# Block transposes instead of TensorE transposes in a routed feed-forward part, and a new order of steps in the batches ahead of it

**Profile.** One profiled execution on the slowest core, in us unless ns is written; L12 is line 12 of the kernel. 1 busy time (PEld: TensorE's weight loads), 2 busy tenths in 40 slices (PEclk: granted clock), 3 DMA queues, 4 the chain that ended last, 5 costly groups with the idle time before them and its releaser, 6 DMA issues.

```text
span 344.9 us, 4230 instructions
## 1 busy us (share of the span) xinstructions
PE 296.9 (86%) x1336; PEld 219.1 (64%) x1336; DVE 186.5 (54%) x448; ACT 122.0 (35%) x224; POOL 75.7 (22%) x91
## 2 busy tenths in 40 slices
PE   0281978999797989799997999999999999999980
PEld 0161857879686968688884575555755556776660
DVE  5989889889998989848450222222223222222220
ACT  5135653857386637512202212212212212212110
POOL 5825000000000000002772012304233332212211
PEclk9995898999999999969999999999999999999997
DMA  8999940000000000699336931374633332311121
GB/s 247 434 353 362 428 192 0 0 2 30 0 0 0 30 1 0 216 387 356 112 109 150 398 80 31 57 249 73 234 46 48 47 49 44 47 15 17 15 30 15
DMA packets 14993, 42.30 MB, mean 123 GB/s; under 512 B 1664, under 2 KB 12160, under 8 KB 13184
## 3 DMA queue, kind: packets, MB, share of 16 engines
q1 hardware_dynamic: 10032, 28.80, 22.9%
q0 software_dynamic: 4800, 13.14, 15.9%
q10 hardware_dynamic: 144, 0.14, 0.3%
HBM read 32.96 MB, written 9.12 MB: 122 GB/s over the span
## 4 chain that ended last, share of the span: by engine, by line
PE 49%; DVE 24%; issue 9%; POOL 8%; ACT 6%; DMA 2%; DVEq 0%; ACTq 0%; SPq 0%; POOLq 0%
PE ps L1225 30%; PE ps L1226 8%; POOL slots L464 4%; DVE sb_weights L741 4%; DVE sb_weights L744 4%; PE ps L1251 3%; PE ps L1133 2%; DVE sb_weights L753 2%; PE ps L1144 1%; DVE sb_gate_times_tanh L817 1%; PE ps L1095 1%; PE ps L1219 1%; DVE sb_weights L774 1%; DVE sb_weights L758 1%; ACT L549 1%
## 5 line engine op out<-in xcount | busy, mean ns | idle before, releaser
L1133 PE MATMUL ps<-sb_x_t,sb_weights 128*128 128x256 f32 x320 | 72.3, 383 | 7.1 <-DVE sb_shared_act L823 7.1
L1225 PE MATMUL ps<-sb_weights,sb_slot_x_t 128*128 x192 | 71.6, 522 | 0.8 <-ACT sb_slot_x_t L679 0.7
L1133 PEld LDWEIGHTS ps<-sb_x_t,sb_weights 128*128 128x128 f32 x320 | 60.7, 192 | 16.7 <-DVE sb_shared_act L823 8.7
L1056 DVE TENSOR_TENSOR sb_shared_act<-sb_shared_act,ps 128x640 f32<-128x640 f32 x20 | 16.4, 821 | 86.4 <-PE ps L1225 69.3
L478 POOL DMA_INDIRECT out<-sb_weighted,sb_slot_token_idx x24 | 37.4, 1557 | 104.2 <-DVE sb_slot_token_idx L1072 56.2
L1225 PEld LDWEIGHTS ps<-sb_weights,sb_slot_x_t 128*128 128x128 f32 x192 | 35.3, 190 | 32.6 <-issue 31.8
L464 POOL DMA_INDIRECT slots<-sb_x_rows,sb_slot_idx x16 | 15.8, 985 | 133.2 <-DVE sb_slot_idx L994 128.6
L1144 PE MATMUL ps<-sb_weights,sb_shared_act 128*128 128x256 f32 x160 | 39.2, 400 | 4.2 <-DVE sb_shared_act L823 4.2
L1225 PE MATMUL ps<-sb_weights,sb_shared_act 128*128 x160 | 37.7, 382 | 0.9 <-ACT sb_shared_act L675 0.9
L1144 PEld LDWEIGHTS ps<-sb_weights,sb_shared_act 128*128 128x128 f32 x160 | 31.3, 199 | 10.8 <-DVE sb_shared_act L823 6.6
L675 ACT COPY sb_shared_act<-ps 128x640 f32<-128x640 f32 x20 | 13.8, 692 | 62.0 <-PE ps L1251 62.0
(11 more groups left out here) (188 smaller groups left out, 372.4 us busy)
## 6 DMA issues: line engine op xcount, KB each, us to landing
sb_weights<-wall SPq DMA_DIRECT2D x10, 1920.0 KB, 14.2
slots<-sb_zero_row SPq DMA_DIRECT2D x1, 2600.0 KB, 24.5
sb_slot_rows<-slots SPq DMA_DIRECT2D x20, 130.0 KB, 2.2
out<-sb_base_rows SPq DMA_DIRECT2D x4, 256.0 KB, 2.1
sb_weights<-fT SPq DMA_DIRECT2D x1, 768.0 KB, 5.5
sb_weights<-xT SPq DMA_DIRECT2D x1, 768.0 KB, 7.0
out<-sb_weighted,sb_slot_token_idx POOLq DMA_INDIRECT x24, 3.8
sb_weights<-fT SPq DMA_DIRECT2D x1, 256.0 KB, 3.6
```

Of the source, the lines that this page charges most:

```text
L1056: v.tensor_tensor(GA, SG, psGU[p][:, I:2 * I], ALU.mult).then_inc(s_ga_done, 1)
L1133: last = mm(PS[:, c % 4, g * T:(g + 1) * T], WE[:, E + j, a0:a0 + P], X2T[:, hc, :], start=(hc == 0), stop=(hc == CC - 1))
L1225: return mm(out_cols, lhsT, wflat[:, bass.ds(e * WCOLS + a0, n)], start=start, stop=stop)
```

**Old kernel.**

- time, median of 3 runs: 343.41 us (343.39 to 343.41)
- time of the profiled execution: 346.84 us
- its span: 344.9 us
- PE busy, whole span: 296.9 us (86%), 1336 instructions
- DVE busy, whole span: 186.5 us (54%)
- ACT busy, whole span: 122.0 us (35%)
- PE, DVE and ACT busy in 70 to 102 us (32 us of batches 2 and 3): 29.68, 29.46 and 18.90 us
- PE, DVE and ACT busy in 235 to 275 us (40 us of the routed part): 40.00, 10.41 and 8.62 us
- share of PE ps L1225 in the chain that ended last: 30%

**Reference program.**

```python
def _bi_wkv(r, k, v, w, u, time_emb):
    tf = jax.nn.sigmoid(jnp.sum(time_emb, axis=-1))[:, None, None]
    decay = jnp.exp(-jnp.exp(w))[None, :] * (0.5 + 0.5 * tf[:, :, 0])
    ek = jnp.exp(jnp.minimum(k, 30.0))
    ekv = ek * v
    # a = a * decay + ekv_t; b = b * decay + ek_t, forward (nf, df) and backward (nb, db)
    ...
    euk = jnp.exp(jnp.minimum(u[None, None, :] + k, 30.0))
    num = nf + nb - ekv + euk * v
    den = df + db - ek + euk
    return jax.nn.sigmoid(r) * (num / jnp.maximum(den, 1e-08)) * (0.8 + 0.2 * tf)

def _L0_attn_ref(x, W_in, b_in, W_gate, b_gate, forget_lambda):
    input_gate = jnp.einsum('btd,ed->bte', x, W_in) + b_in
    recurrence_gate = jnp.einsum('btd,ed->bte', x, W_gate) + b_gate
    alpha = jnp.exp(-8.0 * jax.nn.softplus(forget_lambda) * jax.nn.sigmoid(recurrence_gate))
    beta = jnp.sqrt(1.0 - alpha ** 2 + 1e-06)
    return _linear_scan(alpha, beta * jax.nn.sigmoid(input_gate) * x)

def _L0_ffn_ref(x, w_router, wg, wu, wd, sg, su, sd):
    scores = jax.nn.sigmoid(jnp.einsum('th,eh->te', xt, w_router))
    topk_w, topk_i = jax.lax.top_k(scores, 2)
    topk_w = topk_w / jnp.sum(topk_w, axis=-1, keepdims=True)
    ...
    gate = jax.nn.silu(jnp.einsum('th,eih->tei', xt, wg))
    up = jnp.einsum('th,eih->tei', xt, wu)
    expert_out = jnp.einsum('tei,ehi->teh', gate * up, wd)
    out = jnp.einsum('te,teh->th', comb, expert_out)
    ...

x = x + _L0_attn_ref(cond(x, f, f), ...)
x = x + _L0_ffn_ref(cond2(x, f, f), ...)
```

**Modification.** In the routed part, from the third visit on, rows come in by eight transfers that place 32-channel pieces on 32 partitions, and one more for four columns of weights and token numbers; VectorE turns 32x32 blocks, which completes the transposition. The activations are turned by VectorE in 32x32 blocks and then moved between groups of 32 partitions by 16 copies, 6 on VectorE and 10 on ScalarE. Only the last visit's activations are still turned on TensorE. GAT has two buffers. In the batches, ScalarE's function tables are loaded by explicit calls, one of them a set that holds both logarithm and exponential; shared products stand singly between attention steps on VectorE; the next batch's keys are prepared ahead of the last shared product; TensorE makes 5 shared chunks ahead of the projection, not 6. Batch 0 has no VectorE reciprocal any more and uses the logarithm and exponential of the other batches, and most of GpSimd's part in it moves to VectorE. Outside the lines shown, `keys`, the scans and the sums are only split into single steps.

```diff
     dead = ACTS[:, :, :, :].rearrange("p j i t -> p (j i t)")
     SG = carve(dead, used2, I)
     GA = carve(dead, used2, I)
-    GAT = carve(dead, used2, I)
+    GAT = [carve(dead, used2, I) for _ in range(2)]
+    GB = WIN[:, :, :, :].rearrange("p g c n -> p (g c n)")[:, 0:I]
     YB = sb("weighted", [P, NYB, C])
     WB = [WE[:, E + j, :] for j in range(NSH)]
...
     flat = PS[:, :, :].rearrange("p b n -> p (b n)")
     psI, psR, psL, psB = PS[:, 4, :], PS[:, 5, :], PS[:, 6, :], PS[:, 7, :]
     psGU = [flat[:, 0:3 * 512], flat[:, 3 * 512:6 * 512]]
-    psA = flat[:, 6 * 512:6 * 512 + I]
-    psX = flat[:, 6 * 512 + I:6 * 512 + I + C]
+    psA = [flat[:, 6 * 512:6 * 512 + NLA * P], flat[:, 7 * 512:7 * 512 + I - NLA * P]]
     LOGC = TB * E
     CUMC, TOTC = 64, 64 + TT * E
+
+    def shifted(p, q, r):
+        src = GB[q * QUAD:(q + 1) * QUAD, :].rearrange("p (i r j) -> p i r j", r=NQ, j=QUAD)[:, :, r, :]
+        dst = GAT[p][r * QUAD:(r + 1) * QUAD, :].rearrange("p (i q j) -> p i q j", q=NQ, j=QUAD)[:, :, q, :]
+        return dst, src
+
+    BY_DVE = [(q, q) for q in range(NQ)] + [(0, 1), (1, 0)]
+    BY_ACT = [(q, r) for q in range(NQ) for r in range(NQ) if (q, r) not in BY_DVE]
     block = ctx.enter_context(nc.Block())
...
-        for t in range(NXS):
+        blocks = slots.rearrange("(j q i) c -> j i q c", q=NQ, i=QUAD)
+
+        def load_slots(t):
+            i, j = t % NXK, ORDER[t]
+            for r in range(NQ):
+                for cc in range(CC):
+                    c0 = cc * P + r * QUAD
+                    sp.dma_start(XK[r * QUAD:(r + 1) * QUAD, i, cc, :, :],
+                                 blocks[j, :, :, c0:c0 + QUAD]).then_inc(s_xk[i], 16)
+            sp.dma_start(XM[:, i, :], tiles[:, j, C:ROW]).then_inc(s_xm[i], 16)
+
+        for t in range(2):
             sp.dma_start(XS[:, t, :], tiles[:, ORDER[t], :]).then_inc(s_xs[t], 16)
-        sp.wait_ge(s_base, B)
-        sp.dma_start(out_v[:, B - 1, :, :], BASE[:, :, :]).then_inc(s_out_stored, 16)
-        for t in range(NXS, NTILES):
-            sp.wait_ge(s_xt_done, t - NXS + 1)
-            sp.wait_ge(s_w_done, t - NXS + 1)
-            sp.dma_start(XS[:, t % NXS, :], tiles[:, ORDER[t], :]).then_inc(s_xs[t % NXS], 16)
+        for t in range(2, 2 + NXK):
+            load_slots(t)
+            if t == 2:
+                sp.wait_ge(s_base, B)
+                sp.dma_start(out_v[:, B - 1, :, :], BASE[:, :, :]).then_inc(s_out_stored, 16)
+        for t in range(2 + NXK, NTILES):
+            sp.wait_ge(s_xkt_done, t - NXK - 1)
+            sp.wait_ge(s_w_done, t - NXK + 1)
+            sp.wait_ge(s_ti_done, t - NXK + 1)
+            load_slots(t)
     @block.gpsimd
     def _(pool):
...
-            pool.wait_ge((s_fb0, s_fb1)[L], 1)
-            pool.wait_ge((s_euv0, s_euv1)[L], 1)
-            g.tensor_tensor(two(EU[L][:, 1, :]), data(SF[:, 1, :]), two(EU[L][:, 1, :]),
-                            ALU.add).then_inc((s_ns0, s_ns1)[L], 1)
-        pool.wait_ge(s_thi, 1)
-        pool.wait_ge(s_z0, 1)
-        g.tensor_scalar(THI, THI, 1.0, None, ALU.add).then_inc(s_thi1, 1)
-        pool.wait_ge(s_thi1, 1)
-        g.tensor_tensor(data(XB), two(THI), Z1[:, :, :], ALU.mult).then_inc(s_xb0, 1)
+        pool.wait_ge(s_den1, 1)
+        pool.wait_ge(s_fb1, 1)
+        pool.wait_ge(s_euv1, 1)
+        g.tensor_tensor(two(EU[1][:, 1, :]), data(SF[:, 1, :]), two(EU[1][:, 1, :]), ALU.add).then_inc(s_ns1, 1)
...
         pool.wait_ge(s_down_done, B)
-        for i in range(NXS):
-            pool.wait_ge(s_xs[i], 16)
+        pool.wait_ge(s_xk[2], 16 * CC * NQ)
         for m in range(2):
             second_weights(m)
         k = 0
...
+            exp_ln_set()
             invert(n, n1, 0)
-            for c in range(1, BEFORE_PROJECT):
-                tanh_gate(m, c)
-            gates(n, n1)
-            for c in range(BEFORE_PROJECT, BEFORE_BETA):
-                tanh_gate(m, c)
+            exp_tanh_set()
+            tanh_gate(m, 2)
+            recurrence_gate(n, n1)
+            alpha(n, n1)
+            tanh_gate(m, 3)
+            alpha_square(n, n1)
+            tanh_gate(m, 4)
+            input_gate(n, n1)
+            tanh_gate(m, 5)
+            if not last:
+                decays(n1, n2, 0)
+            one_minus(n, n1)
+            tanh_gate(m, 6)
+            sqrt_set()
             beta(n, n1)
+            exp_tanh_set()
+            tanh_gate(m, 7)
+            exp_ln_set()
             invert(n, n1, 1)
+            exp_tanh_set()
+            tanh_gate(m, 8)
             tanh_x1(n, n1)
-            for c in range(BEFORE_BETA, NSH * IC):
-                tanh_gate(m, c)
+            tanh_gate(m, 9)
             if last:
                 act.wait_ge(s_lg, B)
                 a.activation(SC[:, :, :], LG[:, :, :], ACT.Exp).then_inc(s_r_e, 1)
             else:
-                next_keys(n, n1)
+                keys(n1, n2)
+                exp_uk(n1, n2, 0)
             base_rows(m, n)
...
-
-
-        def slot_x(t, p):
-            act.wait_ge(s_xt_done, t + 1)
-            act.wait_ge(s_at_done, t - 1)
-            act.wait_ge(s_up_done, t - 1)
-            a.copy(XST[:, p, :, :].rearrange("p c n -> p (c n)"), psX).then_inc(s_xst_done, 1)
-
-        def silu(t, p, first):
+        silu_tanh_set()
+
+
+        def silu(t, p):
             act.wait_ge(s_gate_done, t + 1)
-            if not first:
+            if t:
                 act.wait_ge(s_ga_done, t)
             a.activation(SG, psGU[p][:, 0:I], ACT.Silu).then_inc(s_sg_done, 1)
-        def act_t(t):
-            act.wait_ge(s_at_done, t + 1)
-            a.copy(GAT, psA).then_inc(s_att_done, 1)
+        def shift(t, p):
+            act.wait_ge(s_gb_done, t + 1)
+            if t >= 2:
+                act.wait_ge(s_dn_done, t - 1)
+            for q, r in BY_ACT:
+                dst, src = shifted(p, q, r)
+                last = a.copy(dst, src)
+            last.then_inc(s_att_done, 1)
         for t, ps in ((0, psI), (1, psR)):
             act.wait_ge(s_xt_done, t + 1)
             a.copy(XST[:, t, :, :].rearrange("p c n -> p (c n)"), ps[:, 0:C]).then_inc(s_xst_done, 1)
         base_rows(B - 1, B)
-        silu(0, 0, True)
+        silu(0, 0)
         for t in range(1, NTILES):
-            act_t(t - 1)
-            if t + 1 < NTILES:
-                slot_x(t + 1, (t + 1) % 2)
-            silu(t, t % 2, False)
-        act_t(NTILES - 1)
+            shift(t - 1, (t - 1) % 2)
+            silu(t, t % 2)
...
-                                   ALU.mult).then_inc((s_z0, s_z1)[L], 1)
+        def parameters():
+            v.tensor_scalar(par("hb"), par("bias"), 0.5, None, ALU.mult)
+            v.tensor_scalar(par("os"), par("ctt"), -0.05, -0.45, ALU.mult, ALU.add)
+
+        def gated_first():
+
+            dve.wait_ge(s_ns0, 1)
+            dve.wait_ge(s_th0, 1)
+            v.scalar_tensor_tensor(two(EU[0][:, 1, :]), two(TH), 1.0, two(EU[0][:, 1, :]), ALU.add,
+                                   ALU.mult).then_inc(s_zp0, 1)
+            dve.wait_ge(s_rc0, 1)
+            dve.wait_ge(s_den0, 1)
+            v.tensor_tensor(two(EU[0][:, 0, :]), two(EU[0][:, 0, :]), Z1[:, :, :], ALU.mult).then_inc(s_t0, 1)
+            dve.wait_ge(s_zp0, 1)
+            v.scalar_tensor_tensor(two(EU[0][:, 1, :]), two(EU[0][:, 1, :]), column("os", 0), Z1[:, :, :],
+                                   ALU.mult, ALU.mult).then_inc(s_nr0, 1)
+            dve.wait_ge(s_t0, 1)
+            dve.wait_ge(s_nr0, 1)
+            v.scalar_tensor_tensor(Z1[:, :, :], two(EU[0][:, 0, :]), -2.0, two(EU[0][:, 1, :]), ALU.add,
+                                   ALU.mult).then_inc(s_z0, 1)
         def first_front():
-            keys(0, 1)
-            scans(0, 1, 0, False)
+            scans(0, 1, 0, False, parameters)
             scans(0, 1, 0, True)
             euk_v(0, 1, 0)
-            sums(0, 1, 0, both=False)
-            divided(0, Z1)
-            sigmoid_times(0, Z1)
-            dve.wait_ge(s_ns0, 1)
+            both_ways(0, 1, 0)
+            den_sum(0, 1, 0)
+            den_guard(0, 1, 0)
+            num_sum(0, 1, 0)
+            gated_first()
             scans(0, 1, 1, False)
             scans(0, 1, 1, True)
             euk_v(0, 1, 1)
-            sums(0, 1, 1, both=False)
-            divided(1, X2T)
+            both_ways(0, 1, 1)
+            den_sum(0, 1, 1)
+            den_guard(0, 1, 1)
+            gated_input(0, 1)
+            scaled_input(0, 1)
             recurrence(0, 1)
-            sigmoid_times(1, X2T)
-
-        def front(n, n1, m):
+            residual(0, 1)
+            residue(0, 1, 1)
+            quotient(0, 1, 1)
+            newton(0, 1, 1)
+            sigmoid_times(0, 1, 1, X2T)
+
+        def front(n, n1, m, last):
             keys(n, n1)
             scans(n, n1, 0, False)
             scans(n, n1, 0, True)
+            both_ways(n, n1, 0)
+            euk_v(n, n1, 0)
+            den_sum(n, n1, 0)
+            shared_mul(m, 0)
```

(185 more changed lines are left out.)

145 lines of the change are left out of this document (94 added, 51 removed).

**After the run.** The kernel now needs 5.4% less time.

The changed kernel takes 325.59 us (median of 6 runs, 324.47 to 327.73) against 343.7 us before (6 runs, 343.39 to 346.7; four of them lie within 343.4 to 344.0 us and two at 346.7). The ratio is 0.946 with a 95% interval of 0.940 to 0.951: faster by about 18 us. The profiled execution after took 324.5 us with a span of 322.4 us. The profiled execution before took 346.84 us, 3.4 us more than the 343.41 us of its kernel's first runs, so the two spans differ by 22.5 us and the medians by 18.1 us.

The account below looks back on a forecast made before the run. TensorE was taken to bound the routed part, VectorE batches 1 to 3 with TensorE close behind. Savings of 14 us (routed part), 6 us (batches 1 to 3) and 2 us (batch 0) sum to 22 us: 321.5 us, between 314 and 331 us.

Parts of the forecast that it names:

- the replacement work: Routed part: work replacing TensorE's transposes stays off the path; 3 us ScalarE copies, about 2.5 us VectorE per 6.45 us visit.
- the routed term: Routed part: transposes of 0.77 us leave TensorE in 18 to 19 visits, 14.6 us, about 14 with first visits unchanged.
- the start of the routed part: Routed part's start: new loads go ahead of the second experts' weights, standing against the gains; no size given.
- The batches' term: Batches 1 to 3: tables loaded ahead, early keys and interleaved products save 2 us a batch, 6 us in all.
- VectorE bounding: Batches 1 to 3: VectorE bounds each, TensorE close behind, 29.5 and 29.7 us busy of 32.
- VectorE's waits would close: Batches 1 to 3: most of VectorE's waits of 0.82 and 1.25 us close, with some gaps after dependent steps.
- Batch 0 was forecast at 2 us: Batch 0: two reciprocals of 3.35 us go; short steps return to VectorE and waits for ScalarE come; net 2 us.
- The strongest way to a slower kernel: Routed part's loads: 1,152 pieces at 0.126 us take 9.1 us a visit, time about 369 us; slower had 0.10.

**Why the prediction was right, and what it missed.**

The prediction was 321.5 us (343.4 - 22 is 321.4) as the sum of three gains, 14 us in the routed part, 6 us in batches 1 to 3 and 2 us in batch 0, with a range of 314 to 331 us. The measured median is 325.6 us: the direction and the range held, and the gain was about 18 us instead of 22. By the traces 10.5 us came from the routed part, about 5.4 us from batches 1 to 3 with the router, 3.2 us from batch 0 and 0.6 us from the stretch between the first scatter and the first routed matmul, and 0.5 us was lost at the end.

The main cause of the measured gain is that seven transposes a visit left TensorE, which bounded the routed part without a gap. A visit in the middle went from 7.22 to 6.46 us, as forecast. With seven transposes a visit put back on TensorE, for which nobody waits, the visit took 7.22 us again and the kernel 339.71 us: they cost 14.1 us by the medians and 13.5 us by the traces. Alone on the old batches the new routed part took 333.45 us, 10 us less than the 343.7 us of the kernel before. That VectorE and ScalarE can carry the replacement work was right too: ScalarE's ten copies take 3.33 us (forecast 3), VectorE's new steps 2.85 us (forecast 2.5), and the copies end 1.1 us before down needs them.

The step that missed is the size of the routed term: the forecast counted 14 us, and 10.5 us came. It named the start of the routed part, where new loads go ahead of the second experts' weights (those of the mixed visits), but gave it no price, and what it named came the other way round: no matmul waited for the weights; the last row blocks were late, in landing for 12.04 us beside 3.93 MB of weights. There TensorE waits 3.08 us in the third visit and its clock falls to 0.69 of full speed behind the wait. With the second of those weight loads held back until the row blocks had landed, and nothing else changed, the wait was gone and the kernel took 320.9 us, 4.7 us less; from first matmul to last weighting it then took 134.04 us against 149.29 before, 15.25 us less. The full term was there, and the late blocks cost 4.7 us of it: 3.1 us of waiting, about 1.3 us of lower clock and 0.4 us until the matmuls followed each other again. The clock's part did not come in every kernel: with the new routed part on the old batches it stayed at 1.00 behind a wait of 2.87 us. A further 1.02 us goes in a wait of the first down for ScalarE's copies, which no other work covers there, where before 0.77 us went in a wait for the first activations; and 0.5 us goes at the end, where the last accumulation into HBM starts 1.9 us after the start of its weighting instead of 1.4, as it waits for the one ahead, which started 4.6 us earlier.

The batches' term, forecast at 2 us a batch and 6 us in all, was about right in size: some 5.4 us came, once 3.2 us of lower clock in the profiled execution before are taken out. It is not even over the batches. Batch 1 gave 2.7 us (its granted clock was 0.95 before and 0.99 after, which has a part in that), batch 2, clear of the clock, 1.84 us (35.93 to 34.09), and batch 3 with the router about 1 us. The forecast read 29.5 us of VectorE and 29.7 us of TensorE in 32 us as VectorE bounding; by these figures neither leads. The forecast said VectorE's waits would close, and they did in part: its idle time in batch 2 went from 3.05 us (35.93 - 32.88 busy) to 1.77 us (34.09 - 32.32). What it did not see is that the two halves need each other. With automatic table loads in the new order the batch took 36.55 us, with VectorE's old order, ScalarE's new one and tables by hand 37.40 us, of which 1.7 us was a lower clock; neither is clearly better than the old 35.93 us, allowing for the clock. Tables by hand with the old order on both engines were not tried. The new order places VectorE's next step close behind the inversions, so a 1.28 us load between logarithm and exponential is waited for in full: VectorE waited 2.30 and 1.50 us for the two inversions, against 1.03 and 0.22. In the old order VectorE waited 0.82 us for the keys and 1.32 us for a gate, and the earlier inversion did not remove that.

The Trainium skill (ScalarE: Activation LUTs, Table sets: the hidden batching unit) has the rule for this: a logarithm followed by an exponential needs one load, as one set holds both. The trace agrees where that set was loaded by hand: 0.63 us of logarithm from 79.48 and 0.63 us of exponential from 80.14, with no load between. With automatic loads it does not hold: there a load of 1.28 us stood between the two, beside the one ahead of the logarithm.

Batch 0 was forecast at 2 us and gave 3.2 us. The reciprocals' 6.7 us left VectorE, and a wait came in: ScalarE stands 5.41 us, until 22.75 us, for the chain of small parameter steps on GpSimd. This was read from the trace and not tried by itself.

The strongest way to a slower kernel was that 1,152 small pieces a visit would take 9.1 us at the mean time of the queue's old packets, 0.126 us each. The small packets take 0.0126 us each on the mean, ten times less, 0.9 us a visit. The bound of the forecast came from packets of 2.9 KB. The caution that such packets say little about 128 bytes was right.

A reader who compares the two profiles alone would find 22.5 us and take the forecast of 22 for exact. The profiled execution before took 3.4 us more than its kernel's median, and 3.2 us of that are matmuls at the end of batch 3 at a granted clock of 0.59 (145 to 153 us); the same batches, with the new routed part, ran there at 1.00 and took 2.9 us less.

**What to carry to other kernels.**

Price the start and the end of a pipeline by themselves: a term that is exact for a visit in the middle lost 4.7 us of 15 because at the start the row loads shared the transfer engines with two weight loads, and holding back one of them gave it back. When a new schedule and a removed latency are tried one at a time, a failure of each alone does not say what both together give. Before two profiles are subtracted, compare each profiled execution with the median of its kernel.

**What the runs showed of the hardware.**

- Transfer packets of 128 bytes and less, 100 bytes on the mean, took 0.0126 us each of a transfer engine, against 0.126 us on the mean of the old 2.9 KB packets. Landing was another matter: 12.04 us for a transfer of 16 KB beside 3.93 MB of weights.
- SyncE needed 0.43 us to issue each of its transfers in the middle of the routed part, so eight took 3.7 us of a visit's 6.46; while 3.93 MB of weights were loading, eight took 7.15 us.
- Copies of 32x160 took 0.33 us on ScalarE and 0.26 us on VectorE; a block transpose of 128x640 took 0.84 us and one of 128x256 0.45 us.
- TensorE's granted clock fell behind some short waits and not behind others: to 0.59 behind waits of 1.25 and 0.57 us at the end of batch 3 before the change, to 0.69 behind the wait of 3.08 us after it, and to 0.66 behind the same wait, of 2.67 us, with VectorE's old order. With the routed part alone it stayed at 1.00 behind 2.87 us, and with automatic table loads behind 2.73 us. The full clock is 2.4 GHz and the lower level 1.2 GHz, and ten instructions of down took 2.25 us at the one and 4.47 us at the other. With old batches and the new routed part the stretch at the end of batch 3 ran at 1.00, with almost the same program there, so the fall there does not come with the instructions alone; this can carry much of the spread of 3 to 5 us between runs, which was not shown.
